# W1 products with the weights standing and the tokens streaming, in the expert loop of a vision tower

### What is the reference?

```python
t = rmsnorm(x, norm_scale)                                  # 2048 x 192
top_vals, top_idx = top_k(einsum("bth,eh->bte", t, gate_w) + gate_b, 4)
comb = one_hot(top_idx) weighted with softmax(top_vals)     # 2048 x 16
h = einsum("nh,ech->nec", t_flat, mlp1_w) + mlp1_b          # 768 columns: gate and linear parts
a = min(h_glu, 7) * sigmoid(1.702 * min(h_glu, 7)) * (clip(h_lin, -7, 7) + 1)   # 384
y = einsum("nec,ehc->neh", a, mlp2_w) + mlp2_b
out = x + einsum("neh,ne->nh", y, comb)
```

### What was edited?

W1's products change roles: 128 columns of weights stand, and the 128 tokens stream, so that the hidden values arrive with the hidden index in the partitions, six blocks of five matmuls. The transposes of the activation are gone, and both halves are made from the activation in SBUF. The tile's transposes come between the W1 and the W2 products and four tiles ahead, with three buffers for their copies. On VectorE the low half of tile t+1 comes ahead of the gating of tile t+2, and on ScalarE the high half is made in the step of its own tile, last.

```diff
-        Ct, Cb = carve([2, 3, P], F16), carve([2, P], F16, parts=67)
+        Ct, Cb = carve([3, 3, P], F16), carve([3, P], F16, parts=67)
...
                 ve.wait_ge(s_u, t + 1)
+                wait(ve, s_ahi, t - 1)
+                wait(ve, s_alo, t - 1)
                 ve.scalar_tensor_tensor(out=av[:, p, :], in0=sg[:, p, :], scalar=SIGMAX, in1=uu[:, p, :],
                                         op0=ALU.min, op1=ALU.mult).then_inc(s_a, 1)
...
                 ve.wait_ge(s_ahi, t + 1)
-                ve.scalar_tensor_tensor(out=al[:, p, :], in0=bank[6][:, 0:HID], scalar=SA / (S1 * S1),
+                ve.scalar_tensor_tensor(out=al[:, p, :], in0=av[:, p, :], scalar=SA / (S1 * S1),
                                         in1=ah[:, p, :], op0=ALU.mult, op1=ALU.subtract).then_inc(s_alo, 1)
             for t in range(-2, STEPS - 1):
-                if t + 2 < STEPS:
-                    gated(t + 2)
                 if t + 1 >= 0:
                     low_half(t + 1)
                 if t + 2 < STEPS:
+                    gated(t + 2)
                     times_sigmoid(t + 2)
...
             def copy_tile(t):
-                p = t % 2
+                p, q = t % 2, t % 3
 
                 ac.wait_ge(s_tr, t + 1)
-                ac.activation(Ct[:, p, :, :], trs[p][:, 0:384].rearrange("p (c t) -> p c t", c=3), ACT.Copy)
-                ac.activation(Cb[0:D1, p, :], trs[p][0:D1, 128:256], ACT.Copy).then_inc(s_tc, 1)
+                ac.activation(Ct[:, q, :, :], trs[p][:, 0:384].rearrange("p (c t) -> p c t", c=3), ACT.Copy)
+                ac.activation(Cb[0:D1, q, :], trs[p][0:D1, 128:256], ACT.Copy).then_inc(s_tc, 1)
...
             def high_half(t):
                 p = t % 2
-                ac.wait_ge(s_at, t + 1)
-                ac.activation(ah[:, p, :], bank[6][:, 0:HID], ACT.Copy, scale=SA / (S1 * S1)).then_inc(s_ahi, 1)
+                ac.wait_ge(s_a, t + 1)
+                wait(ac, s_l2, t - 1)
+                ac.activation(ah[:, p, :], av[:, p, :], ACT.Copy, scale=SA / (S1 * S1)).then_inc(s_ahi, 1)
...
-            for t in range(-3, STEPS):
-                if t + 3 < STEPS:
-                    copy_tile(t + 3)
+            for t in range(-4, STEPS):
                 if 0 <= t + 2 < STEPS:
                     sigmoid(t + 2)
-                if 0 <= t + 1 < STEPS:
-                    high_half(t + 1)
+                if t + 4 < STEPS:
+                    copy_tile(t + 4)
                 if 0 <= t:
                     weighted(t)
+                if 0 <= t + 2 < STEPS:
+                    high_half(t + 2)
...
             def hidden(t):
-                p = t % 2
+                p, q = t % 2, t % 3
...
-                for m in range(2):
-                    o = bank[1 + m + 2 * p][:, 0:HID]
-                    c = slice(HID * m, HID * (m + 1))
-                    mm(o, Ct[:, p, 0, :], W1s[:, e, 0, c], start=True, stop=False)
-                    mm(o, Ct[:, p, 2, :], W1s[:, e, 0, c], start=False, stop=False)
-                    mm(o, Ct[:, p, 0, :], W1s[:, e, 1, c], start=False, stop=False)
-                    mm(o, Ct[:, p, 1, :], W1s[:, e, 2, c], start=False, stop=False)
-                    ins = mm(o, Cb[0:67, p, :], W1s[0:67, e, 3, c], start=False, stop=True)
+                for m in range(2 * HC):
+                    o = bank[1 + m // HC + 2 * p][:, P * (m % HC):P * (m % HC + 1)]
+                    c = slice(P * m, P * (m + 1))
+                    mm(o, W1s[:, e, 0, c], Ct[:, q, 0, :], start=True, stop=False)
+                    mm(o, W1s[:, e, 0, c], Ct[:, q, 2, :], start=False, stop=False)
+                    mm(o, W1s[:, e, 1, c], Ct[:, q, 0, :], start=False, stop=False)
+                    mm(o, W1s[:, e, 2, c], Ct[:, q, 1, :], start=False, stop=False)
+                    ins = mm(o, W1s[0:67, e, 3, c], Cb[0:67, q, :], start=False, stop=True)
                 ins.then_inc(s_l1, 1)
-
-            def hidden_transposes(t):
-                pe.wait_ge(s_a, t + 1)
-                wait(pe, s_alo, t)
-                for m in range(HC):
-                    ins = pe.transpose(bank[6][:, P * m:P * (m + 1)], av[:, t % 2, P * m:P * (m + 1)], ident)
-                ins.then_inc(s_at, 1)
...
-            for t in range(-3, STEPS):
-                if t + 3 < STEPS:
-                    tile_transposes(t + 3)
+            for t in range(-4, STEPS):
                 if 0 <= t + 2 < STEPS:
                     hidden(t + 2)
                 if 0 < t + 3 < STEPS:
                     experts[t + 3] = expert(t + 3)
-                if 0 <= t + 1 < STEPS:
-                    hidden_transposes(t + 1)
+                if t + 4 < STEPS:
+                    tile_transposes(t + 4)
                 if 0 <= t:
                     down(t)
```

More of the change, by code:

```diff
@@ L237, in build @@
         s_tr = sem("s_tile_transposed"); s_tc = sem("s_tile_copied"); s_l1 = sem("s_hidden"); s_sg = sem("s_sigmoid")
-        s_lin = sem("s_linear_clipped"); s_u = sem("s_gated"); s_a = sem("s_a"); s_at = sem("s_a_transposed"); s_ahi = sem("s_a_high"); s_alo = sem("s_a_low")
+        s_lin = sem("s_linear_clipped"); s_u = sem("s_gated"); s_a = sem("s_a"); s_ahi = sem("s_a_high"); s_alo = sem("s_a_low")
         s_l2 = sem("s_y"); s_y = sem("s_y_weighted"); s_sc = [sem(f"s_scattered{k}") for k in range(2)]
```

### Where does the old version spend its time?

How to read it: one execution, slowest core, us unless ns; L and a number is a source line. 1 busy time by engine, 2 the same in 40 slices (tenths; PEclk the granted TensorE clock), 3 DMA queues, 4 the chain that set the end, 5 groups by cost and what they waited for, 6 DMA issues and landing times.

```text
span 517.7 us, 10640 instructions
## 1 busy us (share of the span) xinstructions
PE 401.3 (78%) x2921; PEld 283.5 (55%) x2921; DVE 322.5 (62%) x898; ACT 248.3 (48%) x589; POOL 251.8 (49%) x204
## 2 busy tenths in 40 slices
PE   0465419779988887674199999999999999999930
PEld 0341106647656565321067777777777777777720
DVE  0668784576899978850066766766767767767620
ACT  0649672353644443200056666666656656656520
POOL 7788840000036656556315555455455455555550
PEclk9999999897999887788589999999999999999985
DMA  8999925500012222253224444444444544444435
GB/s 236 266 256 262 275 64 113 155 2 1 17 48 80 77 76 93 93 159 99 75 49 67 74 72 66 69 78 65 79 69 68 78 67 65 78 69 70 52 35 117
DMA packets 43281, 49.64 MB, mean 96 GB/s; under 512 B 7834, under 2 KB 34716, under 8 KB 43228
## 3 DMA queue, kind: packets, MB, share of 16 engines
q1 hardware_dynamic: 25006, 29.93, 22.5%
q0 software_dynamic: 16256, 17.38, 20.2%
q10 hardware_dynamic: 1966, 1.66, 1.4%
HBM read 29.41 MB, written 21.35 MB: 98 GB/s over the span
## 4 chain that ended last, share of the span: by engine, by line
PE 49%; DMA 15%; issue 5%; DVE 4%; POOL 3%; ACT 1%; SPq 0%; POOLq 0%; ACTq 0%; DVEq 0%
DMA xs<-R 14%; PE pair L1239 11%; PE pair L1228 5%; PE pair L1217 5%; PE pair L1221 5%; PE pair L1219 5%; PE pair L1218 5%; PE pair L1220 5%; PE pair L1200 3%; POOL xs L346 2%; DMA out<-R 1%; PE pair L1242 1%; PE pair L1080 1%; PE pair L1081 0%; DVE R L470 0%
## 5 line engine op out<-in xcount | busy, mean ns | idle before, releaser
L716 DVE TENSOR_SCALAR R<-pair 128x384 f32<-128x384 f32 x79 | 44.0, 557 | 95.6 <-PE pair L1221 95.6
L360 POOL DMA_INDIRECT out<-R x40 | 64.0, 1600 | 66.1 <-ACT R L934 66.1
L360 POOL DMA_INDIRECT acc_odd<-R x39 | 62.7, 1609 | 53.1 <-ACT R L934 53.1
L346 POOL DMA_INDIRECT xs<-R x64 | 63.0, 985 | 32.0 <-DMA xs<-R 23.8
L1239 PE MATMUL pair<-W2s,R 128*128 x711 | 71.6, 246 | 0.8 <-ACT R L934 0.8
L922 ACT ACTIVATE R<-pair 128x384 f32<-128x384 f32 x79 | 38.7, 490 | 60.5 <-PE pair L1221 60.5
L314 POOL DMA_INDIRECT R<-in_x,idx_sb x42 | 55.6, 1323 | 13.9 <-issue 12.5
L1239 PEld LDWEIGHTS pair<-W2s,R 128*128 128x128 f16 x711 | 60.4, 98 | 2.2 <-issue 1.0
L916 ACT ACTIVATE R<-pair 128x384 f16<-128x384 f16 x79 | 38.1, 482 | 35.9 <-PE pair L1200 35.9
L1221 PE MATMUL pair<-W1s,R 67*128 x158 | 52.2, 330 | 0.0
L1217 PE MATMUL pair<-W1s,R 128*128 x158 | 52.1, 330 | 0.0
(11 more groups left out here) (232 smaller groups left out, 772.3 us busy)
## 6 DMA issues: line engine op xcount, KB each, us to landing
R<-xs SPq DMA_DIRECT2D x79, 104.5 KB, 2.0
W1s<-in_m1a SPq DMA_DIRECT2D x14, 384.0 KB
W2s<-in_m SPq DMA_DIRECT2D x14, 288.0 KB
W1s<-in_m1c SPq DMA_DIRECT2D x14, 192.0 KB
acc_odd<-lz SPq DMA_DIRECT2D x17, 96.0 KB, 1.8
W1s<-W1s SPq DMA_DIRECT2D x1, 1536.0 KB, 10.1
out<-h_all SPq DMA_DIRECT2D x8, 192.0 KB
out<-acc_odd POOLq DMA_DIRECT2D x1, 1536.0 KB, 10.6
```

The costliest lines, as they stand in the source:

```text
L346: po.indirect_dma_start(out=xs, out_offset=bass.IndirectOffsetOnAxis(ap=sl_i[:, q, n:n + 1], axis=0), in_=rowb[:, q, j, :], in_offset=None ...
L360: po.indirect_dma_start(out=(out, acc_odd)[t % 2], out_offset=bass.IndirectOffsetOnAxis(ap=li, axis=0), in_=yv[:, t % 4, :], in_offset=Non ...
L716: ve.tensor_scalar(lin[:, p, :], bank[2 + 2 * p][:, 0:HID], (LIMIT + 1) * S1, (1 - LIMIT) * S1, ALU.min, ALU.max).then_inc(s_lin, 1)
```

### How fast was the old version?

| what | before |
|---|---|
| time, median of 3 runs (lowest, highest) | 526.71 us (522.62, 532.28) |
| the profiled execution | 519.46 us, span 517.7 us |
| TensorE busy, whole span | 401.3 us (78%) |
| VectorE, ScalarE, GpSimd busy, whole span | 322.5, 248.3, 251.8 us |
| 300 to 400 us, inside the expert loop: TensorE busy, granted clock | 100.00 of 100.00 us, 1.00 |
| the same stretch: VectorE, ScalarE, GpSimd busy | 68.67, 61.08, 53.85 us |
| 225 to 300 us: TensorE busy, granted clock | 53.70 of 75.00 us, 0.84 |
| one step, first W1 matmul to first W1 matmul | 350.75 to 353.70 us |
| two VectorE operations that don't depend on each other, start to start (L721, L734) | 350.28 to 350.75 us |

### What was predicted before the run?

The loop of VectorE and ScalarE (2.92 us), not TensorE (2.69 us), was to hold the step near 2.94 us instead of 2.96. Saving 1.6 us there and about 1.5 in the drain: 526.7 - 3 = 523.5 us, range 514 to 531.

### What happened to the run time?

Run time went up by 31.2%.

The changed kernel takes 690.81 us (median of 10 runs, 685.76 to 700.11) against 526.54 us (10 runs, 522.62 to 532.28) before: a ratio of 1.3124, 95% interval 1.3075 to 1.3173. Some executions of either kernel are one to three per cent longer than the rest at a lower granted clock; the ratio leaves them out, and the profiled execution of the changed kernel was one of them (704.43 us, span 702.6 us). The added time lies in the expert loop, and is read there step by step. The stages ahead of the loop, which no kernel here changes, vary by themselves: the loop's first clip came anywhere from 261.5 to 281.4 us in the profiles of this study. So single executions are compared by the loop's step and only roughly by their whole time.

A forecast was written before the change was run, and what follows sets the result against it.

The forecast's parts named there:

- 30 products at that spacing take 1.69 us.: W1 on TensorE: 30 products of 128 columns, started about 0.056 us apart like the three tile transposes, take 1.69 us.
- the whole step forecast: One tile's step in the expert loop: expected to stay near 2.94 us instead of 2.96.
- The loop of VectorE and ScalarE: In the expert loop, the operations from clip round to the next clip sum to 2.92 us, keeping the step near 2.94.
- the gain: TensorE in the expert loop: it would need only 2.69 us for a tile instead of 2.96, a saving not expected to show.
- Gate to times sigmoid: In the VectorE and ScalarE loop: expected at 0.66 us, the same as clip to gate.
- high half to low half: In the VectorE and ScalarE loop, from ScalarE's operation to VectorE's: expected at 0.52 us.
- The drain: End of the expert loop: loses the activation's transposes and a hand-over in each last step, about 1.5 us less.
- The way to slower that I named: TensorE, idle some 0.25 us a step, gets less clock (0.84): step 3.2 us, time 546 us; slower overall had chance 0.11.
- The 11% for a slower kernel: Whole kernel: chance 0.11 of a slower result, beside 0.69 within 2% and 0.20 faster by over 2%.
- the 0.33 us of the transposes that were dropped: TensorE in each step: the transposes of the activation take 0.33 us, which the change drops.
- 0.17 + 0.83: TensorE in each step: 0.17 us for the next tile's transposes plus 0.83 us for W2's products with the bias.

### Why was the prediction wrong?

The forecast was 523.5 us, no real change; the kernel took 690.81 us. The main cause: splitting W1's ten products of 384 columns into 30 of 128 tripled the instructions with which TensorE's queue (its sequencer, which hands instructions on to the array) works out the addresses of the expert's weights, from 8 to 24 in a step, and each costs about 0.126 us of the queue. With 24 of them the queue can't keep ahead of the array, and it bounds the loop: a step, the work on one tile of 128 rows, takes 5.08 us instead of 2.96. When the number of the expert was read once and all addresses stood ready in registers, with the same matmuls on the same array, the step was 2.877 us and the time 516.3 us.

- **"30 products at that spacing take 1.69 us."** This is the step that failed: W1's 30 products were priced at the spacing of the three tile transposes, 0.056 us. That was right for the array: with constant addresses, or with addresses ready in registers, the products stood 0.056 us apart, and in the latter case all 30 took 1.70 us. But the transposes' addresses are constants. W1's depend on the tile's expert, and four of each five products have a new one; these stood 0.12 us apart, and W1 took 3.08 us from first start to last. I counted columns and weight loads, and not the queue's own instructions, which are in no row of busy time and stand at nothing in the sum.
- **The same instructions had been free before**, and so the groups of busy time that I read gave no warning. Ten products of 384 columns keep the array for 0.16 us each, longer than the 0.126 us of an address, and W2's nine of 192 columns have six addresses; in a step of the kernel before, the addresses of W1's two blocks were ready 0.3 and 0.6 us ahead of their weight loads. With 128 columns the array needs 0.056 us and the queue 0.126. The price stood in the trace before: a block of W1 with four such instructions took 0.5 us of the queue there too, about 0.125 us each. 24 of them are 3.0 us, more than the whole step forecast. The kernel before with nothing but its W1 products split in three took 693.6 us and 5.115 us a step, so neither the change of roles nor the new order makes the loss.
- **TensorE's read of the expert number**, once a step, was not in my sum, since it hardly delayed the array before. A sign was there: in the stretch from 300 to 400 us the weight loads of the activation's transposes, which stand right behind the read, waited for "issue" 23 times, 4.4 us in all. After the change, 0.84 us passed between the last W1 product and the transposes, while the queue held the read and its register work. With all weights at constant addresses the step was 2.876 us whether the number was still read in each step or not: the read's cost, some 0.7 us a step, is also a consequence of the lost lead.
- **The loop of VectorE and ScalarE** (clip, gate, times sigmoid, high half, low half, clip) was forecast at 2.92 us, as the bound that eats the gain. It was there and measured 2.874 to 2.877 us in the four kernels in which the queue was relieved; in one of them the chain of waits ran through just these operations, 0.66 + 0.60 + 0.59 + 0.56 + 0.47 us. Gate to times sigmoid was taken 0.06 us too long, high half to low half 0.04 too short. That part was right within 0.05 us, but the changed kernel never got so far; from 400 to 500 us VectorE waited 1.57 us a step for W1 (31.4 us in 20 waits).
- **The drain**, forecast 1.5 us shorter, was not: 25.5 us from the last clip to the end before, 26.0 after.
- **The way to slower that I named**, less clock for TensorE once it idles, did set in, since the granted clock was 0.93 from 300 to 400 us where it had been 1.00 before, but it was not the cause: that stretch and one at 1.00 held the same 78 VectorE operations in 100 us. The 11% for a slower kernel were put on the wrong mechanism, and its 546 us fell 145 us short.

The first size of my explanation was wrong too: 0.06 us for each address instruction, and as much for each matmul, gave 577 us for W1 with constant addresses, which took 532.7 us. Half of W1's blocks with constant addresses gave the size: 12 instructions fewer shortened the step from 5.078 to 3.567 us, 0.126 us each, as in the kernel before. Where in these 0.126 us the 80 ns beyond the 46 ns of the record go was not measured.

The step's 2.12 us more, times 78, are 165.4 us, against 164.3 us between the medians. In the step read from the trace they are some 1.6 us in W1's products and 0.7 us at the read, while the 0.33 us of the transposes that were dropped brought almost nothing (from the tile's transposes to the next W1 product 1.28 us, by the forecast 0.17 + 0.83).

### What carries over to other kernels?

Where an operand's address depends on a value read at run time, count the distinct addresses of a step and set them against the time that the array works: many short matmuls with computed addresses are bound by the queue even though the array alone would be quick. Before splitting such a product, look in the view by line for the instructions that the queue handles itself and how far ahead of their matmul they run; that lead is the slack, and an occasional read of a number into a register hides only as long as it lasts. How fast they follow each other in one block prices them even where nothing waits for them. The spacing of matmuls with ready addresses may be used for others only where the queue keeps ahead.

### What did the hardware show that I had not expected?

- An address instruction is recorded with 46 ns but takes 0.126 us of the queue's time in a step bound by it, and about 0.125 us in the kernel before, where nothing waited for it.
- Register addresses cost nothing by themselves: 30 products whose addresses stood in registers ran 0.056 us apart, as with constants.
- Weights could be changed for every 128 columns without loss: 30 products, each with its own load, kept 0.056 us at a granted clock of 1.00, the spacing of the three tile transposes.
- Reading the expert number is recorded with 0.34 us (median after the change), and 0.15 us of register work follow; the gap seen is 0.6 to 0.8 us. The Trainium skill, "DMA: Bandwidth & Descriptors", section "Latency and other measured facts", gives a floor of some 600 ns for a `tensor_load`. The trace does not bear that out for the load alone: one starting at 456.2 us is recorded with 0.31 us, and the queue's next instruction starts 0.4 us after it.
